# Accumulating three value parts in PSUM: five narrow matmuls for two wide ones, in windowed attention

## The chip, the cores and the metric

The kernel runs on one core of one Trainium2 chip. Its time is device time in microseconds (us), the median of several executions of the same program. One execution was also taken by the hardware profiler, and every row quoted here comes from that one.

## The reference

For each of 8 sequences of 512 tokens with 128 features: a layer norm, then windowed attention with 16 heads of 8 features (each query sees itself and the 63 keys before it), multiplied by the SiLU of a routed feed-forward layer, and added to the input. The attention, cut to its core:

```python
q, k, v = ((x @ W.T).reshape(B, S, H, hd).transpose(0, 2, 1, 3) for W in (Wq, Wk, Wv))
scores = jnp.einsum('bhsd,bhswd->bhsw', q, kw) / hd ** 0.5     # kw, vw: the 64 keys and values of a window
attn = jax.nn.softmax(jnp.where(valid, scores, -jnp.inf), axis=-1)
out = jnp.einsum('bhsw,bhswd->bhsd', attn, vw)
...
x = x + s * silu(ffn(xn))                                        # s = out @ Wo.T
```

The products must be close to float32, so q, k and v are held as sums of bfloat16 parts.

## The kernel before

**Pass 1** (to about 283 us) computes for each sequence (a "batch") the queries, keys and values, splits each into three bfloat16 parts and stores them in DRAM, and computes the feed-forward layer's gate `g_t` in between. The values' tile `v_tok` holds for each token and head 25 columns (`VC`): 8 of part 0, 8 of part 1, 8 of part 2, and a one.

**Pass 2** runs over 8 batches of 8 blocks of 64 queries. Each block is a **step**, and every engine has its own written order of it; steps are software-pipelined, so one step on TensorE handles several blocks at different stages. The rows name instructions by their line:

- SyncE (SP) loads the stacks of parts of q and k for half a batch, a "unit" (`load_stack`, 9 transfers, L283 and L287) and the values (`load_values`, L295), and stores results (`store`, L302). `during` sets its order: the stack load for the next batch's first unit stands behind the store of the last batch's tile 2, which waits for the residual (VectorE, L890) of step 3; the second unit's behind a store that waits for step 7. Every wait holds up all that follows on that queue.
- TensorE's order in a step k is: `scores` of block k (two half groups of a mask product, L1063, and 8 head products, L1065, each), `values` of block k-3, `shift` of block k-1 (32 small matmuls that subtract the row maxima from the scores, L1079), then in even steps the output projection (L1108) or in odd ones a transpose back (L1112), a transpose of normalised rows (L1103), and the transpose of the row maxima of block k (L1072). A score group waits until the exponentials of two blocks earlier have freed its bank (`prob_ok`).
- VectorE: row maxima of both halves (L842), the reciprocal of the denominators (L866), the sum of the value parts (L870), the negated maxima (L849), the normalised output (L877), the high part of the maxima (L855), the gate product (L885, even steps) or the residual (L890, odd steps), the low part (L859), on which the shift waits.
- ScalarE: exponentials of both halves (L594), two copies of transposed output (L611), float16 high parts of the probabilities (L601). GpSimd: the low parts (L461), on which the value matmuls wait (`plo_ok`).

**The values.** For each pair of heads two matmuls with 50 columns, 2 × 25, go to one PSUM tile: the probabilities' high part times all three value parts and the one, and the low part times the same, so each part has its own columns. VectorE then adds the three parts' columns, and multiplies by the reciprocal of the last column.

Of the kernel before, what the change touches and what calls it, by code (L numbers as in the profile page):

```python
# [17 lines left out]
P = 128  # L18
BATCH, SEQ, D = 8, 512, 128
HEADS, HD, WINDOW = 16, 8, 64  # L20
# [15 lines left out]
PAIRS = POS // 2  # L36
PARTS = 3
VC = PARTS * HD + 1
UNIT = SEQ // 2
UNIT_BLOCKS = UNIT // BLK  # L40

# [14 lines left out]
def build(nc, x, wq, wk, wv, wo, gate_k, gate_b, w_gate, w_up, w_down, sw_gate, sw_up, sw_down, out):  # L56
    f32, f32r = mybir.dt.float32, mybir.dt.float32r
    bf16, f16 = mybir.dt.bfloat16, mybir.dt.float16
    ALU, ACT, AX = mybir.AluOpType, mybir.ActivationFunctionType, mybir.AxisListType
# [5 lines left out]
    with ctx:  # L65
        def sb(name, shape, dt):
            return ctx.enter_context(nc.sbuf_tensor(name, shape, dt))

        def sem(name):
            return ctx.enter_context(nc.semaphore(name))  # L70

        def wait(eng, s, v):

            if isinstance(v, int) and v <= 0:
                return
            eng.wait_ge(s, v)
# [42 lines left out]
        rest = [work[:, n * SEQ:(n + 1) * SEQ] for n in range(3)]  # L119
        v_tok = sb("v_tok", [P, TILES, HEADS, VC], bf16)  # L120
# [32 lines left out]
        v_win = [sb(f"v_win{u}", [P, 2, UNIT_BLOCKS // 2, HEADS * VC], bf16) for u in range(2)]  # L153
# [5 lines left out]
        p_hi, p_lo = ([work[:, at + p * SEQ // 2:at + (p + 1) * SEQ // 2].bitcast(f16) for p in range(PBUFS)]  # L159
                      for at in (4 * SEQ, 6 * SEQ))  # L160
        o_t, z_t = (work[:, n * SEQ:(n + 1) * SEQ] for n in range(2))
        y_out = work[:, 2 * SEQ:3 * SEQ].rearrange("p (t d) -> p t d", d=D)
        o_sum = sb("o_sum", [P, HEADS, HD], f32)
        o_rec = sb("o_rec", [P, HEADS], f32)
        o_norm = [sb(f"o_norm{p}", [P, D], f32) for p in range(2)]

# [6 lines left out]
        ps_s, ps_pv, ps_o, ps_mx = bank[0:SBANKS], bank[4:6], bank[6], bank[7]  # L173
# [5 lines left out]
        const_ok, pool_step, dve_step, const_in = (sem(n) for n in ("const_ok", "pool_step", "dve_step", "const_in"))  # L179
# [20 lines left out]
        score_ok, mx_ok, mxt_ok, nmf_ok, nmhi_ok, nm_ok, shift_ok = (sem(n) for n in  # L200
            ("score_ok", "mx_ok", "mxt_ok", "nmf_ok", "nmhi_ok", "nm_ok", "shift_ok"))
        prob_ok, phi_ok, plo_ok, pv_ok = sem("prob_ok"), sem("phi_ok"), sem("plo_ok"), sem("pv_ok")
        osum_ok, orec_ok, onorm_ok, ot_ok, otc_ok = (sem(n) for n in ("osum_ok", "orec_ok", "onorm_ok", "ot_ok", "otc_ok"))
        att_ok, z_ok, zt_ok, y_done = (sem(n) for n in
            ("att_ok", "z_ok", "zt_ok", "y_done"))
        y_stored = [sem(f"y_stored{t}") for t in range(TILES)]
# [6 lines left out]

        def heads_view(ap):
            return ap.rearrange("p (t h d) -> p t h d", t=TILES, h=HEADS)

        def loop(eng, body, n):

# [111 lines left out]
        def _(pool):  # L330
# [14 lines left out]
            then(nc.gpsimd.affine_select(out=tri_g[:, :, :], in_=tri_g[:, :, :], compare_op=ALU.is_gt, fill=0.0, base=0,  # L345
                                         pattern=[[1, GROUPS], [-1, GROUPS]], channel_multiplier=0))
            then(nc.gpsimd.memset(c_tok[:, :, :], 0.0))
            nc.gpsimd.memset(v_tok[:, :, :, VC - 1:VC], 1.0).then_inc(const_ok, 1)
            then(nc.gpsimd.memset(expert_row[:, :, :], 0.0))
            for n in range(PARTS):  # L350
                rows = expert_row[n * CPART:n * CPART + EXPERTS, :, :]
# [54 lines left out]
            def part3(n, b):  # L406
                pool.wait_ge(part2_ok[n], b + 1)
                if n < 2:
                    nc.gpsimd.tensor_tensor(qk_part[n][:, 2, :], rest[n], qk_part[n][:, 1, :], ALU.subtract).then_inc(part3_ok[n], 1)
                else:  # L410
                    nc.gpsimd.tensor_tensor(v_tok[:, :, :, 2 * HD:3 * HD], heads_view(rest[2]), v_tok[:, :, :, HD:2 * HD],
                                            ALU.subtract).then_inc(part3_ok[2], 1)

            def normalise_tokens(b):
# [55 lines left out]
        def _(act):  # L470
# [28 lines left out]
            def part1(n, b, src):  # L499
                act.wait_ge(proj_ok[n], b + 1)  # L500
                wait(act, scr_out[n], 16 * b * (PARTS if n < 2 else 1))
                if n < 2:
                    nc.scalar.activation(qk_part[n][:, 0, :], src[:, :], ACT.Copy,
                                         scale=HD ** -0.5 if n == 0 else 1.0).then_inc(part1_ok[n], 1)
                else:
                    nc.scalar.copy(v_tok[:, :, :, 0:HD], heads_view(src[:, :])).then_inc(part1_ok[n], 1)

            def part2(n, b):
                act.wait_ge(rest_ok[n], b + 1)
                if n < 2:  # L510
                    nc.scalar.copy(qk_part[n][:, 1, :], rest[n]).then_inc(part2_ok[n], 1)
                else:
                    nc.scalar.copy(v_tok[:, :, :, HD:2 * HD], heads_view(rest[2])).then_inc(part2_ok[n], 1)

            def bank_out(f, b, p, src=LOOP_BANKS):

# [108 lines left out]
        def _(dve):  # L625
# [129 lines left out]
            def part_rest(n, b, src):  # L755
                dve.wait_ge(part1_ok[n], b + 1)
                wait(dve, part3_ok[n], b)
                if n == 0:
                    nc.vector.scalar_tensor_tensor(out=rest[n], in0=src[:, :], scalar=HD ** -0.5, in1=qk_part[n][:, 0, :],
                                                   op0=ALU.mult, op1=ALU.subtract).then_inc(rest_ok[n], 1)  # L760
                elif n == 1:
                    nc.vector.tensor_tensor(rest[n], src[:, :], qk_part[n][:, 0, :], ALU.subtract).then_inc(rest_ok[n], 1)
                else:
                    nc.vector.tensor_tensor(heads_view(rest[n]), heads_view(src[:, :]), v_tok[:, :, :, 0:HD], ALU.subtract).then_inc(rest_ok[n], 1)

            def bank_out(f, b, p, src=LOOP_BANKS):

# [94 lines left out]
            def denominator(j, p):  # L862
                wait(dve, onorm_ok, j)
                dve.wait_ge(pv_ok, HALVES * (j + 1))
                o = ps_pv[p][:, 0:HEADS * VC].rearrange("p (h c) -> p h c", c=VC)
                nc.vector.reciprocal(o_rec[:, :], o[:, :, VC - 1]).then_inc(orec_ok, 1)  # L866

            def value_sum(j, p):
                o = ps_pv[p][:, 0:HEADS * VC].rearrange("p (h c) -> p h c", c=VC)
                nc.vector.tensor_reduce(o_sum[:, :, :], o[:, :, 0:PARTS * HD].rearrange("p h (n d) -> p h d n", n=PARTS),  # L870
                                        AX.X, ALU.add).then_inc(osum_ok, 1)

            def normalise(j, p):
                dve.wait_ge(osum_ok, j + 1)
                dve.wait_ge(orec_ok, j + 1)
                wait(dve, ot_ok, j - 1)
                nc.vector.tensor_tensor(o_norm[p][:, :].rearrange("p (h a d) -> p a h d", h=2, d=HD),  # L877
                                        o_sum[:, :, :].rearrange("p (a h) d -> p a h d", h=2),
                                        o_rec[:, :].rearrange("p (a h) -> p a h", h=2).unsqueeze(3).to_broadcast([P, HEADS // 2, 2, HD]),
                                        ALU.mult).then_inc(onorm_ok, 1)  # L880

# [11 lines left out]
            def step(b, k, first=False, tail=False):  # L893

                j = b * BLOCKS + k
                rows = not (first and k < PV_LAG) and not (tail and k >= PV_LAG)
                m, p = j - PV_LAG, (k - PV_LAG) % 2
                if not tail:
                    for h in range(HALVES):
                        row_max(j, k, h)  # L900
                if rows:
                    denominator(m, p)
                    value_sum(m, p)
                if not tail:
                    minus_max(j)
                if rows:
                    normalise(m, p)
                if not tail:
                    max_high(j, k)
                if not (first and k < OUT_LAG) and not (tail and k >= OUT_LAG):  # L910
                    out_b, t = b if k >= OUT_LAG else b - 1, (k - OUT_LAG) % BLOCKS // 2
                    if k % 2 == 0:
                        gated(out_b, t)
                    else:
                        residual(out_b, t)
                if not tail:
                    max_low(j, k)
# [10 lines left out]
        def _(pe):  # L928
# [154 lines left out]
            def values(b, j, m):  # L1083

                u, p = j // UNIT_BLOCKS, j % 2
                if j % UNIT_BLOCKS == 0:
                    pe.wait_ge(v_in[u], 16 * 2 * (b + 1))
                wait(pe, otc_ok, m - 1)
                for h in range(HALVES):
                    at = (j * HALVES + h) % PBUFS  # L1090
                    pe.wait_ge(plo_ok, m * HALVES + h + 1)
                    for pr in range(PAIRS):
                        pos = h * POS + 2 * pr
                        dst = ps_pv[p][:, pos * VC:(pos + 2) * VC]
                        v = v_win[u][:, j % 2, j % UNIT_BLOCKS // 2, pos * VC:(pos + 2) * VC]
                        cols = slice(pr * P, (pr + 1) * P)
                        mm(dst, p_hi[at][:, cols], v, start=True, stop=False)  # L1097
                        last = mm(dst, p_lo[at][:, cols], v, start=False, stop=True)  # L1098
                    last.then_inc(pv_ok, 1)

            def rows_transpose(m, p):
# [70 lines left out]
```

## Time and profile before

| | |
|---|---|
| time, median of 3 runs | 514.09 us (513.29 to 517.48) |
| profiled execution | 517.48 us, of which the span is 515.8 us |
| instructions in the span | 16219 |
| VectorE value sums | 64, of 495 ns each |
| value matmuls | 2 × 512, of 188 and 187 ns each |

The span runs from the first instruction of the program to the last. A busy TensorE is not one at its peak: matmuls are pipelined, so one of 188 ns can start every few tens of ns, and the start times tell more than durations. PEld is TensorE's loading of weights, PE its matmuls, DVE is VectorE, ACT ScalarE, POOL GpSimd, SPq the queue of SyncE. A granted clock of 1.00 is 2.4 GHz, 0.50 is 1.2 GHz.

### The profile page before, as it was taken

What the parts mean: (1) busy time and instruction counts of PE and PEld (TensorE: products, weight loads), DVE (VectorE), ACT (ScalarE), POOL (GpSimd) and SP (SyncE); (2) the same over time, 40 slices, a digit from 0 to 9 for tenths busy, and PEclk for the clock granted to TensorE, in tenths of its full rate; (3) what the DMA queues carried; (4) which work ended last, traced back from release to release, by engine and by line L of the source; (5) the groups of instructions that cost most, each with busy time, mean ns of one, the idle gap of its engine ahead of it and who ended that gap; (6) DMA issues with size and microseconds to landing.
All of it is one profiled execution on the core that took longest, in us unless ns stands there. A gap on an engine that the chain in (4) does not pass through costs nothing.

```text
span 515.8 us, 16219 instructions
## 1 busy us (share of the span) xinstructions
PE 431.0 (84%) x5468; PEld 332.3 (64%) x5468; DVE 424.4 (82%) x1107; ACT 299.9 (58%) x628; POOL 315.7 (61%) x284
## 2 busy tenths in 40 slices
PE   3667787898988989899899998796987979687994
PEld 3455565675756757577666776685776857575773
DVE  6889969968889688898964899887696969688794
ACT  3633554454544545446444787687575858577683
POOL 8678685554635546355455576767375748557473
PEclk9759979989899898979999999999798989899896
DMA  8531101102011020110247356767757485847600
GB/s 184 146 93 32 32 32 32 31 33 62 34 31 31 31 61 32 31 31 33 61 74 139 54 102 115 95 105 97 95 81 123 88 113 95 112 76 104 117 10 22
DMA packets 61597, 37.00 MB, mean 72 GB/s; under 512 B 8384, under 2 KB 61568, under 8 KB 61568
## 3 DMA queue, kind: packets, MB, share of 16 engines
q1 hardware_dynamic: 61568, 36.63, 38.2%
q8 instruction: 15, 0.25, 0.2%
q14 instruction: 14, 0.11, 0.1%
HBM read 24.85 MB, written 11.77 MB: 71 GB/s over the span
## 4 chain that ended last, share of the span: by engine, by line
DVE 31%; PE 22%; issue 12%; DMA 9%; SPq 9%; ACT 1%; DVEq 1%; POOLq 0%; POOL 0%; ACTq 0%
DMA q_stack<-q_scr 9%; DVE mx L842 5%; SPq L287 5%; DVE sil L814 4%; PE bank L933 4%; PE bank L935 4%; PE bank L934 4%; SPq L283 3%; PE bank L1063 2%; PE bank L1065 2%; DVE hid L816 2%; PE bank L1079 2%; DVE c_rest L751 2%; PE bank L1000 1%; DVE e_rank L729 1%
## 5 line engine op out<-in xcount | busy, mean ns | idle before, releaser
L428 POOL TENSOR_TENSOR h_lo<-hid,h_hi 128x512 fp32r<-128x512 f32 x72 | 93.0, 1293 | 102.2 <-ACT h_hi L560 99.8
L842 DVE TRANSPOSE_TENSOR_REDUCE mx<-bank 128x16 f32<-128x512 f32 x128 | 84.7, 697 | 24.9 <-PE bank L1065 23.0
L461 POOL TENSOR_TENSOR work<-hid,work 128x512 f16<-128x512 f32 x64 | 72.9, 1161 | 49.7 <-PE bank L1098 32.3
L461 POOL TENSOR_TENSOR work<-sil,work 128x512 f16<-128x512 f32 x64 | 72.9, 1160 | 29.0 <-PE bank L1098 17.8
L814 DVE TENSOR_TENSOR sil<-sil,bank 128x512 f32<-128x512 f32 x64 | 43.8, 685 | 32.8 <-PE bank L1000 21.6
L1079 PE MATMUL bank<-nm,head_row 128*128 128x32 bf16 x2048 | 62.0, 177 | 6.5 <-DVE nm L859 5.2
L1079 PEld LDWEIGHTS bank<-nm,head_row 128*128 128x128 bf16 x2048 | 56.0, 96 | 9.7 <-DVE nm L859 8.7
L554 ACT ACTIVATE sil<-bank 128x512 f32<-128x512 f32 x72 | 42.9, 596 | 29.9 <-PE bank L935 29.7
L1065 PEld LDWEIGHTS bank<-q_stack,k_stack 128*128 128x128 bf16 x1024 | 48.5, 102 | 17.6 <-issue 3.9
L594 ACT ACTIVATE hid<-bank 128x512 f32<-128x512 f32 x64 | 34.7, 595 | 40.4 <-PE bank L1079 40.2
L560 ACT CAST h_hi<-hid 128x512 fp32r<-128x512 f32 x72 | 44.3, 616 | 23.0 <-DVE hid L816 21.7
L1065 PE MATMUL bank<-q_stack,k_stack 128*128 128x64 bf16 x1024 | 54.0, 198 | 0.0
L933 PE MATMUL bank<-xt_hi,gate_hi 128*128 128x512 f32 x72 | 33.6, 467 | 20.0 <-DVE hid L816 17.7
L816 DVE TENSOR_TENSOR hid<-sil,bank 128x512 f32<-128x512 f32 x64 | 44.0, 687 | 2.2
L1063 PE MATMUL bank<-ident_q,mask_t 128*128 128x512 bf16 x112 | 43.8, 391 | 1.0 <-DMA q_stack<-q_scr 1.0
L594 ACT ACTIVATE sil<-bank 128x512 f32<-128x512 f32 x64 | 34.7, 595 | 15.8 <-PE bank L1079 14.9
L1097 PE MATMUL bank<-v_win,work 128*128 128x50 bf16 x512 | 36.8, 188 | 3.1 <-POOL work L461 1.9
L933 PE MATMUL bank<-h_hi,dn_hi 128*128 128x512 f32 x72 | 37.1, 516 | 0.5 <-POOL h_lo L428 0.5
L601 ACT CAST work<-hid 128x512 f16<-128x512 f32 x64 | 36.4, 616 | 0.8
L601 ACT CAST work<-sil 128x512 f16<-128x512 f32 x64 | 36.4, 616 | 0.7
L1098 PE MATMUL bank<-v_win,work 128*128 128x50 bf16 x512 | 36.4, 187 | 0.0
L1097 PEld LDWEIGHTS bank<-v_win,work 128*128 128x128 f16 x512 | 31.1, 98 | 3.9 <-ACT work L611 3.1
(165 smaller groups left out, 1142.6 us busy)
## 6 DMA issues: line engine op xcount, KB each, us to landing
v_win<-v_scr SPq DMA_DIRECT2D x32, 200.0 KB, 4.2
q_stack<-q_scr SPq DMA_DIRECT2D x96, 64.0 KB
k_stack<-k_scr SPq DMA_DIRECT2D x16, 240.0 KB
v_scr<-v_tok SPq DMA_DIRECT2D x8, 400.0 KB, 2.7
q_scr<-qk_part SPq DMA_DIRECT2D x24, 128.0 KB, 2.5
k_scr<-qk_part SPq DMA_DIRECT2D x24, 128.0 KB, 2.3
k_stack<-k_scr SPq DMA_DIRECT2D x16, 160.0 KB
x_all<-in_L_attn_x SPq DMA_DIRECT2D x8, 256.0 KB, 4.4
```

What stands on the lines that cost most here:

```text
L428: nc.gpsimd.tensor_tensor(h_lo[h][:, :], hid[h][:, :], h_hi[h][:, :].bitcast(f32), ALU.subtract).then_inc(hlo_ok, 1)
L461: nc.gpsimd.tensor_tensor(p_lo[k], prob[k][:, :], p_hi[k], ALU.subtract).then_inc(plo_ok, 1)
L594: nc.scalar.activation(prob[at][:, :], ps_s[at][:, :], ACT.Exp).then_inc(prob_ok, 1)
L601: nc.scalar.copy(p_hi[at], prob[at][:, :]).then_inc(phi_ok, 1)
L814: nc.vector.tensor_tensor(sil[k % 2][:, :], sil[k % 2][:, :], ps_u[k % 2][:, :], ALU.mult).then_inc(su_ok, 1)
L816: nc.vector.tensor_tensor(h, sil[k % 2][:, :], ps_c[k % 2][:, :], ALU.mult).then_inc(hid_ok, 1)
L842: nc.vector.tensor_reduce(mx[k % 2][:, h * 2 * POS:(h + 1) * 2 * POS], ps_s[(k * HALVES + h) % SBANKS][:, :].rearrange("p (n q) -> p n q", ...
L933: mm(dst, a_hi, b_hi, start=start, stop=False)
L1063: mm(dst[:, :], mask[:, :], ident_q[:, :, :].rearrange("r h q -> r (h q)"), start=True, stop=True)
L1065: last = mm(dst[:, pos * BLK:(pos + 1) * BLK], k_stack[u][:, head, at:at + 2 * BLK], q_stack[u][:, head, at:at + BLK], start=False, stop=T ...
L1079: last = mm(ps_s[(k * HALVES + h) % SBANKS][:, cols], head_row[:, h * 2 * POS + row, :], nm[k % 2][:, :], start=False, stop=True, skip_gro ...
L1097: mm(dst, p_hi[at][:, cols], v, start=True, stop=False)
```

## The change

The one moves from the last column of a head's 25 to column 8, behind part 0, so that a head's columns are: part 0 (0 to 7), the one (8), part 1 (9 to 16), part 2 (17 to 24). A head's output has 9 columns (`OC`) in place of 25. Per head pair there are now five matmuls, all into the same 18 output columns: high probabilities times part 0 and the one (18 columns), times part 1 (2 × 8, which leave out every ninth output column), times part 2, then low probabilities times part 0 and the one, and times part 1. The product of the low probabilities with part 2 is no longer computed. VectorE's sum and its signal are gone, and the normalised output reads PSUM directly. The tile sizes in DRAM and the transfers are unchanged.

```diff
 VC = PARTS * HD + 1
+OC = HD + 1
+PART_AT = (0, OC, OC + HD)
 UNIT = SEQ // 2
...
             return ap.rearrange("p (t h d) -> p t h d", t=TILES, h=HEADS)
+
+        def v_part(n):
+            return v_tok[:, :, :, PART_AT[n]:PART_AT[n] + HD]
...
             then(nc.gpsimd.memset(c_tok[:, :, :], 0.0))
-            nc.gpsimd.memset(v_tok[:, :, :, VC - 1:VC], 1.0).then_inc(const_ok, 1)
+            nc.gpsimd.memset(v_tok[:, :, :, HD:OC], 1.0).then_inc(const_ok, 1)
             then(nc.gpsimd.memset(expert_row[:, :, :], 0.0))
...
                 dve.wait_ge(pv_ok, HALVES * (j + 1))
-                o = ps_pv[p][:, 0:HEADS * VC].rearrange("p (h c) -> p h c", c=VC)
-                nc.vector.reciprocal(o_rec[:, :], o[:, :, VC - 1]).then_inc(orec_ok, 1)
-
-            def value_sum(j, p):
-                o = ps_pv[p][:, 0:HEADS * VC].rearrange("p (h c) -> p h c", c=VC)
-                nc.vector.tensor_reduce(o_sum[:, :, :], o[:, :, 0:PARTS * HD].rearrange("p h (n d) -> p h d n", n=PARTS),
-                                        AX.X, ALU.add).then_inc(osum_ok, 1)
+                o = ps_pv[p][:, 0:HEADS * OC].rearrange("p (h c) -> p h c", c=OC)
+                nc.vector.reciprocal(o_rec[:, :], o[:, :, HD]).then_inc(orec_ok, 1)
 
             def normalise(j, p):
-                dve.wait_ge(osum_ok, j + 1)
                 dve.wait_ge(orec_ok, j + 1)
                 wait(dve, ot_ok, j - 1)
+                o = ps_pv[p][:, 0:HEADS * OC].rearrange("p (a h c) -> p a h c", h=2, c=OC)
                 nc.vector.tensor_tensor(o_norm[p][:, :].rearrange("p (h a d) -> p a h d", h=2, d=HD),
-                                        o_sum[:, :, :].rearrange("p (a h) d -> p a h d", h=2),
+                                        o[:, :, :, 0:HD],
                                         o_rec[:, :].rearrange("p (a h) -> p a h", h=2).unsqueeze(3).to_broadcast([P, HEADS // 2, 2, HD]),
...
                     denominator(m, p)
-                    value_sum(m, p)
                 if not tail:
...
                         pos = h * POS + 2 * pr
-                        dst = ps_pv[p][:, pos * VC:(pos + 2) * VC]
-                        v = v_win[u][:, j % 2, j % UNIT_BLOCKS // 2, pos * VC:(pos + 2) * VC]
+                        dst = ps_pv[p][:, pos * OC:(pos + 2) * OC].rearrange("p (h c) -> p h c", c=OC)
+                        v = v_win[u][:, j % 2, j % UNIT_BLOCKS // 2, pos * VC:(pos + 2) * VC].rearrange("p (h c) -> p h c", c=VC)
                         cols = slice(pr * P, (pr + 1) * P)
-                        mm(dst, p_hi[at][:, cols], v, start=True, stop=False)
-                        last = mm(dst, p_lo[at][:, cols], v, start=False, stop=True)
+                        mm(dst, p_hi[at][:, cols], v[:, :, 0:OC], start=True, stop=False, skip_group_check=True)
+                        mm(dst[:, :, 0:HD], p_hi[at][:, cols], v[:, :, PART_AT[1]:PART_AT[2]], start=False, stop=False, skip_group_check=True)
+                        mm(dst[:, :, 0:HD], p_hi[at][:, cols], v[:, :, PART_AT[2]:VC], start=False, stop=False, skip_group_check=True)
+                        mm(dst, p_lo[at][:, cols], v[:, :, 0:OC], start=False, stop=False, skip_group_check=True)
+                        last = mm(dst[:, :, 0:HD], p_lo[at][:, cols], v[:, :, PART_AT[1]:PART_AT[2]], start=False, stop=True, skip_group_check=True)
                     last.then_inc(pv_ok, 1)
 
             def rows_transpose(m, p):
```

The copies and differences that fill `v_tok` in pass 1 (L411, L506, L513, L764) write to the new column places and are otherwise as before.

On TensorE, in a middle step of pass 2, from the second score group (bank of scores; `mask_t` the window's mask, `v_win` the loaded values, `work` the probabilities) to the shift, before:

```order
L1063 MATMUL bank<-ident_q,mask_t 128x512 [waits prob_ok]
L1065 MATMUL bank<-q_stack,k_stack 128x64 x8
L1097 MATMUL bank<-v_win,work 128x50 [waits plo_ok,otc_ok]
L1098 MATMUL bank<-v_win,work 128x50
...
L1079 MATMUL bank<-nm,head_row 128x32 [waits nm_ok]
L1079 MATMUL bank<-nm,head_row 128x32 x31
```

and with the change:

```order
L1061 MATMUL bank<-ident_q,mask_t 128x512 [waits prob_ok]
L1063 MATMUL bank<-q_stack,k_stack 128x64 x8
L1089 ISA [waits otc_ok]
L1095 MATMUL bank<-v_win,work 128x18 [waits plo_ok]
L1096 MATMUL bank<-v_win,work 128x2x8
L1097 MATMUL bank<-v_win,work 128x2x8
L1098 MATMUL bank<-v_win,work 128x18
L1099 MATMUL bank<-v_win,work 128x2x8
...
L1077 MATMUL bank<-nm,head_row 128x32 [waits nm_ok]
L1077 MATMUL bank<-nm,head_row 128x32 x31
```

The pair of L1097 and L1098 stands eight times in a step, four for each half; the group of five, L1095 to L1099, eight times as well. So 40 matmuls stand between scores and shift where 16 stood, and nothing else moved.

On VectorE in the same step, from the row maxima of the second half (`mx`) to the low part of the negated maxima (`nm`), before:

```order
L842 TENSOR_REDUCE mx<-bank 128x16 [waits score_ok]
...
L866 RECIPROCAL o_rec<-bank 128x16 [waits pv_ok]
L870 TENSOR_REDUCE o_sum<-bank 128x128
...
L849 TENSOR_REDUCE nm_f<-bank 32x32 [waits mxt_ok]
...
L877 TENSOR_TENSOR o_norm<-o_sum,o_rec 128x8x2x8 [waits ot_ok]
...
L855 CAST nm<-nm_f 32x32 [waits shift_ok]
...
L859 TENSOR_TENSOR nm<-nm_f,nm 32x32 [waits nmhi_ok]
```

and with the change:

```order
L846 TENSOR_REDUCE mx<-bank 128x16 [waits score_ok]
...
L870 RECIPROCAL o_rec<-bank 128x16 [waits pv_ok]
...
L853 TENSOR_REDUCE nm_f<-bank 32x32 [waits mxt_ok]
...
L876 TENSOR_TENSOR o_norm<-bank,o_rec 128x8x2x8 [waits ot_ok]
...
L859 CAST nm<-nm_f 32x32 [waits shift_ok]
...
L863 TENSOR_TENSOR nm<-nm_f,nm 32x32 [waits nmhi_ok]
```

The sum `o_sum` is gone, and `o_norm` is made from the PSUM bank; the order of the rest is the same.

## Rows read from the trace of the kernel before

**Rows 1.** The page's first part: busy time, share, instructions of each engine.

```profile
PE 431.0 (84%) x5468; PEld 332.3 (64%) x5468; DVE 424.4 (82%) x1107; ACT 299.9 (58%) x628; POOL 315.7 (61%) x284
```

**Rows 2.** Busy time by stretch of pass 2: length, engines, granted clock, DMA share, GB/s.

```profile
283.60:304.60 21.00, 19.65 (x467) 15.50 (x466) 18.48 (x52) 16.79 (x35) 13.44 (x13) 1.00 0.46 79
304.60:333.10 28.50, 22.65 (x557) 18.39 (x557) 26.30 (x78) 21.61 (x53) 19.62 (x18) 1.00 0.66 102
...
448.00:477.60 29.60, 24.43 (x556) 19.94 (x556) 24.34 (x72) 20.25 (x48) 18.13 (x16) 0.90 0.62 94
477.60:504.00 26.40, 24.87 (x595) 20.34 (x596) 23.88 (x74) 20.13 (x48) 16.75 (x16) 0.94 0.34 59
```

**Rows 3.** VectorE in order of time, one middle step: start, length, line, operation.

```profile
404.18 0.49 DVE L870 TENSOR_REDUCE o_sum<-bank 128x128 f32<-128x384 f32 x1
404.60 0.26 DVE L849 TENSOR_REDUCE nm_f<-bank 32x32 f32<-32x128 f32 x1
...
405.23 0.27 DVE L890 TENSOR_TENSOR work<-bank,x_all 128x128 f32<-128x128 f32 x1
405.53 0.18 DVE L859 TENSOR_TENSOR nm<-nm_f,nm 32x32 bf16<-32x32 f32 x1
405.75 1.31 DVE L842 TRANSPOSE_TENSOR_REDUCE mx<-bank 128x16 f32<-128x512 f32 x2
```

**Rows 4.** TensorE's matmuls in order of time, the same step.

```profile
404.17 0.28 PE L1072 MATMUL bank<-ident,mx 128*32 128x128 f32 x1
404.29 0.38 PE L1063 MATMUL bank<-ident_q,mask_t 128*128 128x512 bf16 x1
...
404.74 0.38 PE L1063 MATMUL bank<-ident_q,mask_t 128*128 128x512 bf16 x1
...
405.19 0.19 PE L1097 MATMUL bank<-v_win,work 128*128 128x50 bf16 x1
...
405.58 0.18 PE L1098 MATMUL bank<-v_win,work 128*128 128x50 bf16 x1
405.77 0.96 PE L1079 MATMUL bank<-nm,head_row 128*128 128x32 bf16 x32
...
407.12 0.28 PE L1072 MATMUL bank<-ident,mx 128*32 128x128 f32 x1
```

**Rows 5.** ScalarE in order of time: the two exponentials behind that shift.

```profile
406.45 1.08 ACT L594 ACTIVATE hid<-bank 128x512 f32<-128x512 f32 x2 [0.39 <-PE bank L1079]
```

**Rows 6.** The chain of waits from a store to the next batch's first scores.

```profile
405.67 0.37 SPq L302
...
412.86 6.67 DMA q_stack<-q_scr
...
419.66 0.61 PE bank L1063
```

**Rows 7.** TensorE in order of time at a batch's start, idle time in brackets.

```profile
391.70 0.49 PE L1063 MATMUL bank<-ident_q,mask_first 128*128 128x512 bf16 x1 [3.09 <-DMA q_stack<-q_scr]
...
393.28 0.23 PE L1097 MATMUL bank<-v_win,work 128*128 128x50 bf16 x1
...
393.92 0.22 PE L1098 MATMUL bank<-v_win,work 128*128 128x50 bf16 x1
393.96 1.03 PE L1079 MATMUL bank<-nm,head_row 128*128 128x32 bf16 x32
```

**Rows 8.** Busy time of single steps: length, PE, PEld, DVE, ACT, POOL, granted clock.

```profile
391.70:395.60 3.90, 3.90 (x71) 3.43 (x72) 2.05 (x4) 0.92 (x2) 0.42 (x1) 0.56 0.82 121
...
401.40:404.30 2.90, 2.79 (x71) 2.23 (x71) 2.84 (x10) 2.51 (x7) 2.24 (x3) 1.00 0.51 141
```

**Rows 9.** Groups by line in pass 2: busy us, mean ns, idle before.

```profile
L859 DVE TENSOR_TENSOR nm<-nm_f,nm 32x32 bf16<-32x32 f32 x64 | 15.4, 241 | 2.1
```

**Rows 10.** The chain of waits in the first batch: row maxima.

```profile
284.27 1.32 DVE mx L842 x2
...
291.68 1.31 DVE mx L842 x2
```

More of the change, by code:

```diff
@@ L162, in build @@
         y_out = work[:, 2 * SEQ:3 * SEQ].rearrange("p (t d) -> p t d", d=D)
-        o_sum = sb("o_sum", [P, HEADS, HD], f32)
         o_rec = sb("o_rec", [P, HEADS], f32)
@@ L202, in build @@
         prob_ok, phi_ok, plo_ok, pv_ok = sem("prob_ok"), sem("phi_ok"), sem("plo_ok"), sem("pv_ok")
-        osum_ok, orec_ok, onorm_ok, ot_ok, otc_ok = (sem(n) for n in ("osum_ok", "orec_ok", "onorm_ok", "ot_ok", "otc_ok"))
+        orec_ok, onorm_ok, ot_ok, otc_ok = (sem(n) for n in ("orec_ok", "onorm_ok", "ot_ok", "otc_ok"))
         att_ok, z_ok, zt_ok, y_done = (sem(n) for n in
@@ L410, in part3 @@
                 else:
-                    nc.gpsimd.tensor_tensor(v_tok[:, :, :, 2 * HD:3 * HD], heads_view(rest[2]), v_tok[:, :, :, HD:2 * HD],
+                    nc.gpsimd.tensor_tensor(v_part(2), heads_view(rest[2]), v_part(1),
                                             ALU.subtract).then_inc(part3_ok[2], 1)
@@ L505, in part1 @@
                 else:
-                    nc.scalar.copy(v_tok[:, :, :, 0:HD], heads_view(src[:, :])).then_inc(part1_ok[n], 1)
+                    nc.scalar.copy(v_part(0), heads_view(src[:, :])).then_inc(part1_ok[n], 1)
             def part2(n, b):
@@ L512, in part2 @@
                 else:
-                    nc.scalar.copy(v_tok[:, :, :, HD:2 * HD], heads_view(rest[2])).then_inc(part2_ok[n], 1)
+                    nc.scalar.copy(v_part(1), heads_view(rest[2])).then_inc(part2_ok[n], 1)
             def bank_out(f, b, p, src=LOOP_BANKS):
@@ L763, in part_rest @@
                 else:
-                    nc.vector.tensor_tensor(heads_view(rest[n]), heads_view(src[:, :]), v_tok[:, :, :, 0:HD], ALU.subtract).then_inc(rest_ok[n], 1)
+                    nc.vector.tensor_tensor(heads_view(rest[n]), heads_view(src[:, :]), v_part(0), ALU.subtract).then_inc(rest_ok[n], 1)
             def bank_out(f, b, p, src=LOOP_BANKS):
```

## The prediction

> **What bounds the kernel now.** I read the page's shares first: TensorE is busy 84% and VectorE 82% of the span, and there are as many weight loads as matmuls, 5468 each [rows 1]. Neither share names a limit, so I went to the busy times by stretch. The change touches pass 2 only, from 283.6 us on. There the first batch takes 21.0 us, the next six take 173.0 us (304.6 to 477.6; the first 28.5, the last 29.6), and the last one 26.4 us before its tail [rows 2].
>
> Next the order of time inside one middle step. On VectorE [rows 3] an operation starts as the one before it ends, or sooner: the value sum at 404.18 (0.49 us), the negated maxima at 404.60, the residual at 405.23 (0.27), the low part at 405.53 (0.18), the next two row maxima at 405.75. VectorE therefore sets this step. On TensorE [rows 4] it runs from the maximum transpose at 404.17 to the next at 407.12, 2.95 us; the step before it took 2.90 [rows 8], and I use 2.92. In it two masked score groups start at 404.29 and 404.74, 16 value matmuls between 405.19 and 405.58, and 32 shift matmuls wait until 405.77 for VectorE's low part. So TensorE has gaps, but small ones: about 0.15 us ahead of the shift and 0.2 us or more ahead of the transpose: a step without any wait would be 2.95 - 0.36, about 2.6 us.
>
> Then the chain of waits between batches [rows 6]. The loads of the next batch's stacks are issued behind a store that waits for the residual of step 3; from that store at 405.67 to the next batch's first scores at 419.66 are 14.0 us, of which the last landing is 6.67. Four steps last 11.7 us, so TensorE stands idle at each new batch; ahead of the scores at 391.70 for 3.09 us [rows 7], and then runs a stretch at a granted clock of 0.56 [rows 8], for the most part the lower level of 1.2 GHz. So in six batches the end is set by how long the first scores take to the residual of step 3, plus a constant 14.0 us; a delay in steps 4 to 7 comes out of the idle time.
>
> **What the change costs and saves, part by part.**
>
> *More matmuls.* A step has 16 value matmuls before and 40 after. The 16 start 26 ns apart (0.39 us over 15), although each has 50 columns; the 32 shift matmuls, of 32 columns, start 25 ns apart (0.96 less one matmul's 0.18, over 31), the same [rows 4]. So a fixed price for each matmul with its load is what binds below some 50 columns, and narrowing to 18 or 16 saves nothing. I take 25.6 ns: 40 of them are 1.02 us instead of 0.41, and TensorE gets 0.61 us more in each step. Bounds: below, a price that falls with the columns, 17/50 of 25.6 ns or 8.7; above, twice the price, 51 ns, because no matmul of this kernel writes an output with holes in it, as three of the new five do. I take 25.6, since the 32-column row is nearest in size.
>
> *The value sum.* It goes from VectorE. The negated maxima started 0.43 us after the transpose; the transpose takes 0.28 [rows 3, 4], so 0.15 us of that was the sum and comes back. The product with the reciprocal reads PSUM instead, at no price that I count: VectorE will have time. The new part offsets in the value tile (9 and 17 for 8 and 16) change addresses in pass 1 and no count; nothing.
>
> *The new loop.* With VectorE earlier and TensorE later, the shift no longer waits for the low part. Then the next wait is the one of the second score group for the exponentials that free its bank. From the shift's start at 405.77 the exponentials start at 406.45 and take 1.08 us for the two [rows 5], so they end 1.76 us later. A signal takes 0.06 us (low part 405.53 plus 0.18, shift 405.77). Second score group to first value matmul 0.45 (404.74 to 405.19), last value matmul to shift 0.04 (393.92 to 393.96, where the shift did not wait [rows 7]). That is 2.31 us plus the value matmuls: 2.31 + 0.41 = 2.72 before, hidden below VectorE's 2.92; 2.31 + 1.02 = 3.33 after. TensorE's work alone gives nearly that: 2.6 without waits, plus 0.61, is 3.2. So a step goes from 2.92 to 3.33, by 0.41.
>
> *What of it reaches the end.* First batch: three steps have no values; row maxima of step 0 and step 3 start at 284.27 and 291.68 [rows 10], which leaves 13.6 us or 2.72 us a step for the other five. 5 × (3.33 - 2.72) = +3.1. Six batches that loads bind: step 0 runs at the low clock, where 16 value matmuls took 0.68 us [rows 7] and 40 at 27 ns (the shift's spacing there) take 1.08, +0.40; steps 1 and 2, +0.82; from the scores of step 3 to its residual +0.41 less 0.10 that VectorE is quicker, +0.31. Together 1.53, six times: +9.2. Steps 4 to 7 lengthen by 1.6 us and are covered by the 3.09 us of idle time; where that is shorter the cover nearly goes, but not wholly. Last batch: nothing is loaded ahead, 0.40 + 7 × 0.41 = +3.3. Tail: the last values get 0.3 us longer and lose a 0.49 us sum; nothing. Some of VectorE's low parts are slow: the mean of 64 is 241 ns where one takes 180 [rows 3, 9], 3.9 us in all, on the path as VectorE sets the step. With VectorE no longer setting it, I take half of that back, -2.0.
>
> Sum: 3.1 + 9.2 + 3.3 - 2.0 = **+13.6 us**. The profiled execution took 517.48 us (515.8 of span and 1.7 around it) and would take 531.1. It is the slowest of the three runs, 3.4 above the median, which I put down to no part of pass 2; the forecast for the median is 514.1 + 13.6 = **527.7 us**. A change of less than 1%, about 5 us, can't be told from none.
>
> **Rivals.**
>
> *TensorE has the room.* Its weight loads are busy 2.23 of 2.90 us in a middle step [rows 8], so 0.67 us are free of loads and 0.61 would just go in. Against it: the two gaps in its order of time add up to only 0.36 [rows 4], since long mask products run there without a load. If it holds, steps stay at 2.9 and the time is **514**. The Trainium skill (Perfetto Trace Analysis, Identifying the Most-Contended Engine) asks that TensorE's headroom be judged by the busy share of its weight loads, not of its matmuls; by that rule the change is free, and the two gaps of this trace, 0.36 us, contradict it.
>
> *Holes in the output are paid.* If the two runs of eight, in the output and in the values, double the price to 51 ns, a step is 2.31 + 2.04 = 4.35, eight are 34.8 us, and the loads hide behind them: 5 × 1.63 + (6 × 34.8 - 173.0) + 8 × 1.43 = 55, **569**. For it speaks only that no such matmul is in this trace. Against it: 16 columns would have to take longer than the 25.6 ns in which 50 pass now, three times as long for each column. The Trainium skill (PSUM — Partial Sum Buffer, Specifications) says that any non-contiguous access pattern slows matmuls significantly; it speaks against the change, and no row here shows such a pattern.
>
> *Narrow matmuls are cheap* (the other side). At 8.7 ns, 40 cost 0.35 us, less than the 16 now; VectorE still binds and wins its 0.15 us: 0.15 × (5 + 6 × 4 + 8) = 5.6, **508.5**. The same comes if the three successive matmuls with the same weights share one load; equal counts of loads and matmuls [rows 1] speak against that, the 32-column spacing against the first. It decides below (2.92 - 2.31) / 40 = 15 ns a matmul.
>
> *Loads hide it.* If the loads' start did not move with step 3, only the first and last batch would pay: 3.1 + 3.3 = 6.4, less 0.5 of VectorE's, **520**. The store ahead of the loads [rows 6] speaks against it.
>
> *The clock falls.* If smaller matmuls let TensorE drop to 1.2 GHz in the middle of batches, a step is the 3.9 us of the low-clock stretch [rows 8] plus 0.40: 5 × 1.6 + (6 × 34.4 - 173.0) + 8 × 1.4 = 53, **567**. The 32-column shift ran at full clock in these steps, which speaks against.
>
> **How the numbers follow.** Forecast 0.68, room 0.07, holes 0.07, cheap 0.04, loads 0.09, clock 0.05. The forecast's own range is a step of 3.2 to 3.5: with 37 steps that count in full, 522 to 534, and 3 more on each side for the slow low parts, for idle time used up and for the runs' own spread (513.3 to 517.5). The range of 8 in 10 takes in the loads case as well: 518.5 to 539. Slower by over 1% (above 519.2): 0.66 + 0.06 + 0.07 + 0.05 = 0.84. Within 1%: 0.05 + 0.03 + 0.02 = 0.10. Faster: 0.04 of the cheap case and 0.02 of the room case, 0.06.
>
> **What would show it.** 40 value matmuls a step some 25 ns apart, over about 1.0 us; the shift directly behind the last of them; TensorE's mask product waiting for the exponentials; VectorE idle ahead of the row maxima or the transpose's result; steps of 3.3 us; idle time at a new batch down by some 1.5 us while batches last 1.5 us longer. Wrong would be a spacing under 15 or over 30 ns, a shift that still waits for the low part, or batches that keep their length.

## The result and the profile after

The changed kernel takes 581.5 us (median of 12 runs, 567.7 to 591.3), the kernel before 515.8 (12 runs beside it, 511.9 to 519.2). The ratio is 1.106, with a 95% interval of 1.099 to 1.113; it rests on the undisturbed runs, the changed kernel's three from 567.7 to 572.0, and so is lower than that of the medians. Forecast were 527.7 us and a range of 518.5 to 539.0. The direction was right. The size was missed by more than 40 us, for a reason that no part of the prediction named.

The changed kernel's page, its shares and transfers of code, against [rows 1]:

```profile
span 579.2 us, 19218 instructions
PE 469.8 (81%) x7004; PEld 373.1 (64%) x7004; DVE 397.7 (69%) x1043; ACT 300.2 (52%) x628; POOL 315.4 (54%) x284
...
q8 instruction: 63, 1.03, 0.9%
```

VectorE is busy 27 us less, TensorE has 1536 more matmuls with their loads (24 × 64), and yet its busy share fell. The last line is from the part on transfers (queue, count, MB, share): 63 transfers of code, where the page of before has this line:

```profile
q8 instruction: 15, 0.25, 0.2%
```

One middle step on TensorE, in order of time, to be read beside [rows 4]:

```profile
439.80 0.27 PE L1070 MATMUL bank<-ident,mx 128*32 128x128 f32 x1
...
440.39 0.39 PE L1061 MATMUL bank<-ident_q,mask_t 128*128 128x512 bf16 x1
...
440.85 0.17 PE L1095 MATMUL bank<-v_win,work 128*128 128x18 bf16 x1
440.88 0.17 PE L1096 MATMUL bank<-v_win,work 128*128 128x16 bf16 x1
...
441.84 0.17 PE L1099 MATMUL bank<-v_win,work 128*128 128x16 bf16 x1
441.87 0.95 PE L1077 MATMUL bank<-nm,head_row 128*128 128x32 bf16 x32
...
442.92 0.27 PE L1070 MATMUL bank<-ident,mx 128*32 128x128 f32 x1
```

The 40 value matmuls start over 0.99 us, 25.4 ns apart, holes or not; the shift stands 0.03 us behind the last one. From transpose to transpose are 3.12 us here and 3.44 in the next step, 3.28 on average. On VectorE the negated maxima now wait for TensorE (idle time and its cause in brackets), where in [rows 3] they followed the sum at once:

```profile
440.11 0.28 DVE L853 TENSOR_REDUCE nm_f<-bank 32x32 f32<-32x128 f32 x1 [1.01 <-PE bank L1070]
```

So inside a step the kernel does what was forecast. Between batches it does not. TensorE's waits from batch 1 to the last one (who waited for whom: us in total, times, the longest), of the changed kernel and then of the kernel before:

```profile
PE bank L1061 <- issue: 45.7, 5, 10.5
PE bank L1095 <- issue: 9.1, 5, 2.8
PE bank L1061 <- DMA q_stack<-q_scr: 2.8, 3, 1.1
```

```profile
PE bank L1063 <- DMA q_stack<-q_scr: 21.8, 7, 4.8
```

"issue" is a wait with no event behind it. In order of time, at the end of batch 4 and in the middle of batch 5 (of each pair of rows, the first is TensorE's last matmul before the gap, the second the one that waited):

```profile
449.55 0.27 PE L1070 MATMUL bank<-ident,mx 128*32 128x128 f32 x1
458.13 0.60 PE L1061 MATMUL bank<-ident_q,mask_first 128*128 128x512 bf16 x1 [8.31 <-issue]
...
481.21 0.17 PE L1099 MATMUL bank<-v_win,work 128*128 128x16 bf16 x1
483.30 0.18 PE L1095 MATMUL bank<-v_win,work 128*128 128x18 bf16 x1 [1.92 <-issue]
```

The first gap lies where the loop over batches jumps back; in [rows 7] a load was waited for there, 3.09 us. The second gap lies in a run of equal matmuls that wait for nobody. By stretch (length, busy PE, PEld, DVE, ACT, POOL, granted clock, DMA share, GB/s), against [rows 2]:

```profile
392.40:422.60 30.20, 28.46 (x749) 24.29 (x750) 19.88 (x63) 19.12 (x47) 15.94 (x14) 0.90 0.44 75
422.60:458.10 35.50, 26.25 (x748) 22.80 (x748) 20.19 (x66) 21.25 (x50) 20.51 (x18) 0.93 0.63 99
458.10:497.90 39.80, 29.36 (x749) 25.02 (x750) 20.18 (x64) 20.37 (x48) 18.19 (x16) 0.80 0.48 76
```

The six batches from 1 to 6 take 228.2 us, 173.0 before. Of these 55 us the waits at the jump explain 26 (five of 8.3 to 10.5 and one of 0.7, against 20.8 us of load waits in the same places), the gaps inside batches 9, the longer step 17 (48 × 0.36); some 3 us are left, which may be the lower granted clock behind the gaps; no run separates it.

**What the gaps wait for** shows in the transfers of code. TensorE's queue holds 1178 entries (instructions) a batch before: 556 matmuls, 556 loads of weights, 66 others. After, it holds 1562. Counted from the traces, transfers of 16 KB of code that start in each batch from 0 to 7: before 4, 4, 0, 0, 0, 0, 0, 1 (the last one after 504 us); after 4, 9, 9, 6, 3, 9, 9, 8. The loop's body used to be fetched once and stayed; now it is fetched in nearly every turn. The one jump without a long wait, at 422.57, has no such transfer between those at 418.1 and 449.5 us. The gaps and the transfers also agree in time: each of the ten waits marked issue (0.6 us or more, pass 2) ends 2.9 to 3.7 us after a 16 KB transfer has started. At each of the five long ones two transfers start within 1 us, a third follows 4.3 to 7.0 us behind the second, and TensorE goes on only after the third.

### The profile page after: what moved, and what is told of

Same layout as the page of the kernel before. It is cut to its first block, busy times and chain, and to the rows that moved or that the text cites. A ratio compares the mean times of both kernels' runs of the same rounds, so it can differ in the third digit from the quotient of the medians.

```text
span 579.2 us, 19218 instructions
## 1 busy us (share of the span) xinstructions
PE 469.8 (81%) x7004; PEld 373.1 (64%) x7004; DVE 397.7 (69%) x1043; ACT 300.2 (52%) x628; POOL 315.4 (54%) x284
## 4 chain that ended last, share of the span: by engine, by line
PE 44%; DVE 20%; issue 16%; DMA 2%; ACT 2%; SPq 2%; POOL 0%; DVEq 0%; POOLq 0%; ACTq 0%
PE bank L1077 7%; PE bank L1061 6%; PE bank L1063 5%; DVE sil L818 4%; PE bank L931 4%; PE bank L933 3%; PE bank L932 3%; DMA q_stack<-q_scr 2%; PE bank L1095 2%; PE bank L1099 2%; PE bank L1097 2%; PE bank L1096 2%; PE bank L1098 2%; PE bank L1109 2%; DVE hid L820 2%
## 5 line engine op out<-in xcount | busy, mean ns | idle before, releaser
L1095 PE MATMUL bank<-v_win,work 128*128 128x18 bf16 x512 | 69.0, 173 | 11.2 <-issue 9.1
L1099 PE MATMUL bank<-v_win,work 128*128 128x16 bf16 x512 | 68.4, 172 | 0.4 <-issue 0.3
L1097 PE MATMUL bank<-v_win,work 128*128 128x16 bf16 x512 | 68.4, 172 | 0.0
L1098 PE MATMUL bank<-v_win,work 128*128 128x18 bf16 x512 | 68.4, 172 | 0.0
L1096 PE MATMUL bank<-v_win,work 128*128 128x16 bf16 x512 | 68.4, 172 | 0.0
L1063 PEld LDWEIGHTS bank<-q_stack,k_stack 128*128 128x128 bf16 x1024 | 51.8, 104 | 19.3 <-issue 6.5
L1095 PEld LDWEIGHTS bank<-v_win,work 128*128 128x128 f16 x512 | 49.9, 98 | 12.7 <-issue 9.5
L1063 PE MATMUL bank<-q_stack,k_stack 128*128 128x64 bf16 x1024 | 55.9, 202 | 0.0
L853 DVE TENSOR_REDUCE nm_f<-bank 32x32 f32<-32x128 f32 x64 | 17.8, 279 | 55.1 <-PE bank L1070 55.1
L1096 PEld LDWEIGHTS bank<-v_win,work 128*128 128x128 f16 x512 | 50.0, 98 | 0.0
L1099 PEld LDWEIGHTS bank<-v_win,work 128*128 128x128 f16 x512 | 49.5, 97 | 0.6 <-issue 0.6
```

Of the source, the lines that this page charges most:

```text
L1063: last = mm(dst[:, pos * BLK:(pos + 1) * BLK], k_stack[u][:, head, at:at + 2 * BLK], q_stack[u][:, head, at:at + BLK], start=False, stop=T ...
L1095: mm(dst, p_hi[at][:, cols], v[:, :, 0:OC], start=True, stop=False, skip_group_check=True)
L1096: mm(dst[:, :, 0:HD], p_hi[at][:, cols], v[:, :, PART_AT[1]:PART_AT[2]], start=False, stop=False, skip_group_check=True)
L1097: mm(dst[:, :, 0:HD], p_hi[at][:, cols], v[:, :, PART_AT[2]:VC], start=False, stop=False, skip_group_check=True)
L1098: mm(dst, p_lo[at][:, cols], v[:, :, 0:OC], start=False, stop=False, skip_group_check=True)
L1099: last = mm(dst[:, :, 0:HD], p_lo[at][:, cols], v[:, :, PART_AT[1]:PART_AT[2]], start=False, stop=True, skip_group_check=True)
```

## The experiments

Theory **CODE**: the body of TensorE's loop has grown past what stays in its store of instructions, and the time is lost in fetching it. Rivals: **NARROW**, that the matmuls themselves or the clock cost it; and, run by run, some that fit a part of it. Each run's ratio is to runs of the kernel before taken beside it, whose median was 516.0 us for e1 to e4, 516.4 for e5 to e8 and 511.7 for e9 and e10.

### The loop written out

```diff
-            with pe.Fori(1, BATCH) as b:
+            for b in range(1, BATCH):
                 for k in range(BLOCKS):
                     step(b, k)
```

of the changed kernel (e1) and of the kernel before (e2).

> The changed kernel with TensorE's loop over batches 1 to 7 written out as straight code; the same matmuls in the same order. Theory CODE: in the changed kernel the loop's body (1562 entries of TensorE's queue per batch, 1178 before) is fetched anew at each turn, and the 8 to 11 us of idle at the loop's branch and the 2 to 3 us inside a batch are waits for those fetches. Straight code is fetched ahead, so the idle stretches marked issue go (47.7 us now, under 8 then) and the time falls to what the step of 3.3 us gives: 527 us (519 to 535). Theory NARROW: the five narrow matmuls themselves, or the clock that falls with them, cost the time; it stays at 565 to 585 us.

> The kernel before with the same loop written out. CODE: its body of 1178 entries was kept from turn to turn (no fetch of code between 348 and 504 us), so nothing is gained at the branch, and the new fetches run ahead: 514 us within 1% (510 to 520), with some 35 more fetches of 16 KB. NARROW says the same, 514. If writing out code costs or gains something by itself, this run shows how much, and e1 is read against it.

Measured: e1 **527.5 us** (520.4 to 534.7, 4 runs; ratio 1.019, 1.004 to 1.034), e2 **512.9 us** (10 runs; 0.996, 0.991 to 1.002). The same matmuls in the same order, only without the jump (and 44 other entries a batch of the loop's own), and 54 of the 66 us between the medians are gone; the ratio falls from 1.106 to 1.019. e2 shows that writing out by itself gains nothing clear of noise. e1's waits, same view:

```profile
PEld bank L1077 <- issue: 8.6, 6, 2.5
...
PE bank L1061 <- DMA q_stack<-q_scr: 7.7, 6, 2.6
```

TensorE waits for loads again, mostly at the batches' starts, and less than before (7.7 us against 21.8), as forecast. NARROW falls. Waits for code are left inside the batches: six of 0.8 to 2.5 us, 10 us in all where under 8 were expected, with 53 transfers, six a batch. A turn of the changed loop with its nine thus fetches three more than its body takes. e2 has 41 transfers, 26 more than before where some 35 were expected.

### Fewer matmuls, shorter body

From the five matmuls e3 takes away the last one and e4 the last low one and the third high one; e6 is e3 in the second half of a step only. They leave out a part of the sum, as their expectations say. The edit of e4, which has that of e3 in it (without the first line taken away):

```diff
-                        mm(dst[:, :, 0:HD], p_hi[at][:, cols], v[:, :, PART_AT[2]:VC], start=False, stop=False, skip_group_check=True)
-                        mm(dst, p_lo[at][:, cols], v[:, :, 0:OC], start=False, stop=False, skip_group_check=True)
-                        last = mm(dst[:, :, 0:HD], p_lo[at][:, cols], v[:, :, PART_AT[1]:PART_AT[2]], start=False, stop=True, skip_group_check=True)
+                        last = mm(dst, p_lo[at][:, cols], v[:, :, 0:OC], start=False, stop=True, skip_group_check=True)
```

and that of e6:

```diff
-                        mm(dst, p_lo[at][:, cols], v[:, :, 0:OC], start=False, stop=False, skip_group_check=True)
-                        last = mm(dst[:, :, 0:HD], p_lo[at][:, cols], v[:, :, PART_AT[1]:PART_AT[2]], start=False, stop=True, skip_group_check=True)
+                        last = mm(dst, p_lo[at][:, cols], v[:, :, 0:OC], start=False, stop=(h == 1), skip_group_check=True)
+                        if h == 0:
+                            last = mm(dst[:, :, 0:HD], p_lo[at][:, cols], v[:, :, PART_AT[1]:PART_AT[2]], start=False, stop=True, skip_group_check=True)
```

> The changed kernel with four matmuls a head pair in place of five: the product of the low probabilities with value part 1 is left out, so the sum of products is shorter. 32 value matmuls a step, a body of 1434 entries. CODE: the step is 2.31 + 32 x 0.0256 = 3.13 us; if the body is kept, 514 + 0.21 x 37 = 522 us (515 to 530) and the fetches stop after the second batch; if it isn't, the waits at the branch stay and the time is 560 to 575. NARROW: the excess of 66 us is shared by 24 added matmuls, so 16 of them leave 44: 558 us, without a jump.

> As e3 with three matmuls: part 2 with the high probabilities is left out as well. 24 value matmuls a step, a body of 1306 entries. CODE: the step is 2.31 + 0.61 = 2.92 us; kept, the time is that of the kernel before, 514 us (508 to 519); not kept, 550 to 565. NARROW: a third of the excess, 22 us, so 536 us.

> The changed kernel with five matmuls a head pair in the first half of the heads and four in the second (the low probabilities times part 1 left out there): 36 a step, a body of 1498 entries, between the 1434 that were kept and the 1562 that were not. CODE says a jump, and not which side: kept, the step is 3.2 us and the time 519 to 526 us, with 15 to 20 fetches of 16 KB; not kept, 560 us or more with some 60. Rival GRADUAL: half way between 518.5 and 581, 545 to 555 us.

| matmuls a step | entries a batch | 16 KB transfers in pass 2, by batch | time, us | ratio to before |
|---|---|---|---|---|
| 16 (before) | 1178 | 4, 4, 0, 0, 0, 0, 0, 1 | 515.8 | 1 |
| 24 (e4) | 1306 | 4, 5, 0, 0, 0, 0, 0, 1 | 512.3 | 0.995 (0.990 to 1.001) |
| 32 (e3) | 1434 | 4, 6, 0, 0, 0, 0, 0, 1 | 518.5 | 1.009 (1.003 to 1.014) |
| 36 (e6) | 1498 | 4, 6, 0, 0, 0, 0, 0, 1 | 522.3 (4 runs) | no interval |
| 40 (the change) | 1562 | 4, 9, 9, 6, 3, 9, 9, 8 | 581.5 | 1.106 (1.099 to 1.113) |

The page of e6, with four value matmuls fewer in a step than the change:

```profile
q8 instruction: 17, 0.28, 0.3%
```

From 24 to 36 matmuls the time rises by 10 us, about what 12 matmuls of 25.4 ns make in 37 steps (11 us, an estimate); from 36 to 40 by 59. The time jumps at a length of the code between 1498 and 1562 entries, and that decides against GRADUAL and NARROW. Where the loop lies in the code was not varied, so that its length decides, and not how the blocks of 16 KB fall on it, is argued from these lengths and e5, not shown by itself.

The Trainium skill (Runtime: NRT & Kernel Launch, Instruction fetch mechanics) says that TensorE's store holds 2048 instructions as a queue that is refilled in blocks of 256 (16 KiB), and that a taken branch whose target is not in the current window of two such blocks waits for a fetch. The runs agree on the wait and on the block: e1's straight code, 1518 entries a batch, takes six transfers of 16 KB, 253 entries each. They differ on the window, as bodies of 1178 to 1498 entries, over four blocks long, jumped back without a transfer; and a loop's body is lost well below 2048, between 1498 and 1562 entries.

### A long body without narrow matmuls

The kernel before, with two batches in the body of TensorE's loop:

```diff
-            with pe.Fori(1, BATCH) as b:
-                for k in range(BLOCKS):
-                    step(b, k)
+            for k in range(BLOCKS):
+                step(1, k)
+            with pe.Fori(1, BATCH // 2) as i:
+                for n in range(2):
+                    for k in range(BLOCKS):
+                        step(i * 2 + n, k)
```

> The kernel before, every matmul as it was, but TensorE's loop in pass 2 holds two batches in its body: batch 1 stands as straight code ahead of it, then three turns of 2356 entries. Theory CODE: a body of that length is not kept, so code is fetched through all of pass 2 and the two branches back cost 8 to 11 us of issue wait where 3 to 4 us of load wait stood: 10 to 16 us more than before, 524 to 531 us, with no narrow matmul in the kernel. Rival SIZE OF WORK (what counts is the added matmuls in the turn, not its length in code): 514 us within 1%.

Measured: **525.1 us** (ratio 1.024, 1.013 to 1.035), with 46 transfers of code. So a long body costs time without any narrow matmul, and SIZE OF WORK falls. But the expectation missed how. TensorE's waits of e5 over pass 2, and then its longest wait at a jump and inside a batch:

```profile
PEld bank L1063 <- issue: 18.4, 6, 4.1
...
PE bank L1065 <- DMA q_stack<-q_scr: 11.6, 5, 3.8
PE bank L1065 <- issue: 9.5, 9, 4.1
```

```profile
387.42 0.10 PEld L1063 LDWEIGHTS bank<-ident_q,mask_first 128*128 128x128 bf16 x1 [4.07 <-issue]
...
393.51 0.16 PEld L1079 LDWEIGHTS bank<-nm,head_row 128*128 128x128 bf16 x3 [3.19 <-issue]
```

The first row counts six batch starts. Four of them wait for a load, as the matmuls' own row below it says, and only the two jumps for code: 4.1 and 3.9 us, hardly more than the load waits that stood there (3.1 and 3.9). The loss lies in the batches behind the first jump: batch 4 takes 33.7 us in place of 28.0, with the second wait above in it, and batch 5 takes 30.9 in place of 28.3, with another of 2.0. At both jumps TensorE goes on some 3 us after the last of two transfers, where the changed kernel goes on only after a third. Why it needs the third one there, and why that one starts so late, stays open.

### The loads asked for earlier

The prediction took the load behind the residual as the limit of six batches. e7 moves it, in the kernel before, and e8 in e4:

```diff
                     store(b - 1, 1)
                     load_values(b, 1, b * HB)
-                    store(b - 1, 2)
                 if not last:
                     load_stack(b + 1, 0, b * HB + HB // 2)
                 if not first:
+                    store(b - 1, 2)
                     store(b - 1, 3)
                 if not last:
                     load_values(b + 1, 0, b * HB + HB // 2)
-                store(b, 0)
-                if not last:
                     load_stack(b + 1, 1, (b + 1) * HB)
+                store(b, 0)
```

> The kernel before with two moves in SyncE's order: the stack load of the next batch's first unit goes ahead of the store of tile 2, that of the second unit ahead of the store of tile 0. Theory LOADS (the term of the prediction): the first scores of a batch wait for a load that is issued behind the residual of step 3, some 3.2 us after the scores that free the stack; moved ahead, 3 us of the 3.1 to 3.8 us of idle at each of seven batches go: 495 us (490 to 502). Rival QUEUE: the transfers themselves take the time, whenever they are asked for, or a later load takes over: 508 to 514 us.

> Three matmuls a head pair as in e4 (low probabilities times part 1 and high ones times part 2 left out) and SyncE's order as in e7. If both effects are apart: 512 less what e7 gains, 493 us (487 to 500). If the loads no longer wait, TensorE's step of 2.9 us is what is left, 8 x 2.9 = 23.2 us a batch, and the three-matmul form should gain a few us over e7 only if VectorE bound e7's steps; QUEUE: 508 to 512.

Measured: e7 **490.1 us** (ratio 0.955, 0.945 to 0.964), e8 **489.3 us** (0.951, 0.940 to 0.962). A batch of e7, its length and clock:

```profile
404.30:427.90 23.60, 22.18 (x548) 18.44 (x556) 22.74 (x73) 20.09 (x49) 18.05 (x17) 1.00 0.71 120
```

Eight steps of 2.95 us and no wait for a load, at full clock throughout; the pause ahead of a batch, behind which the clock was 0.56 [rows 8], is gone. That term of the prediction holds for the kernel before. e7 and e8 cannot be told from each other: with three matmuls a batch takes 23.5 us against 23.6. Both are faster than the kernel before and than the changed one.

### Code or queue, and the price of the matmuls alone

The same order of loads in the changed kernel, as it is (e9) and with the loop written out (e10); the diffs are those above.

> The changed kernel, its loop as it is, with SyncE's order as in e7. Are the 8 to 11 us at the branch a wait for code, or for code that has to queue behind the stack loads that land at the same time? CODE: the fetches are asked for at the branch itself, whatever the loads do; the waits stay at 8 us or more at most branches and the time at 560 us or more (8 x 3.3 + 8 = 34 us a batch, six of them 206, where e7 has 145: 490 + 61 = 551, plus 10 for waits inside batches and the low clock). Rival CONTENTION: with the loads done earlier a fetch lands in about 1 us, the wait at a branch falls to 2 to 3 us, and the time to 515 to 530 us.

> The changed kernel with the loop written out (e1) and SyncE's order as in e7: what do five matmuls cost where neither code nor loads cover them? By the prediction's step of 3.33 us (3.28 in the trace of the change) against 2.95: e7's 490 us plus 8 x 0.35 in seven batches, 5 x 0.6 in the first: 490 + 19.6 + 3 = 513 us (506 to 519). If loads had not covered steps 4 to 7 in e1, the difference between e1 and e10 would be that between before and e7, 25 us: 502 us.

e9 takes **574.3 us** (ratio 1.126, 1.108 to 1.145), and its waits at the jump are no shorter: five of six, 8.0 to 10.9 us, among them

```profile
488.68 0.10 PEld L1060 LDWEIGHTS bank<-ident_q,mask_first 128*128 128x128 bf16 x1 [10.88 <-issue]
...
528.36 0.11 PEld L1060 LDWEIGHTS bank<-ident_q,mask_first 128*128 128x128 bf16 x1 [10.35 <-issue]
```

So the stack loads are not what makes them long, and CONTENTION falls; CODE's 560 or more holds, though its own sum of 561 was 13 us short. e10 takes **523.8 us** (1.024, 1.009 to 1.040) and missed its 506 to 519. Its trace shows why in part:

```profile
PEld bank L1076 <- issue: 7.1, 6, 2.3
PEld bank L1060 <- issue: 5.3, 16, 0.4
...
PE bank L1097 <- issue: 3.5, 2, 2.2
```

Steps without a wait are 3.12 and 3.44 to 3.48 us, as in the changed kernel; most steps with a wait for code, and those behind them, are 4 to 5.7. Nine such waits make 13 us; with the 23 us expected for the matmuls that is 36, and e10 and e7 lie 34 apart. e10 is no faster than e1 (1.024 against 1.019): it no longer waits for loads, 7.7 us in e1, but 13 us for code where e1 has 10, and the intervals overlap. In e1 and e10 alike each of these waits ends 2.7 to 3.5 us after a 16 KB transfer has started, and that transfer starts only 0.7 to 2.2 us before TensorE stands still. Why straight code asks for it no earlier is not explained.

## Why the prediction was wrong, point by point

- **More matmuls: right.** 25.6 ns each were forecast and 25.4 measured; 18 and 16 columns, and outputs with holes, cost what 50 columns did. The rival of the holes, which gave 569 us, came near the measured time by luck: 0.99 us for 40 matmuls refutes its price of 51 ns, and at this size does not bear out the sentence of the Trainium skill that the prediction quotes for it.
- **The value sum: right.** The negated maxima start 0.31 us behind the transpose (439.80 to 440.11), 0.43 before. The slow low parts, of which the prediction took half back, are gone altogether: the longest takes 183 ns, before 1166.
- **The new loop: right.** 3.33 us forecast, 3.28 measured. The shift no longer waits for VectorE; the mask product waits for the exponentials 25 times in the trace, 9.6 us in all. Nearly all of these waits stand ahead of the first score group of every other step, where the forecast had the second group of each step; steps alternate between 3.12 and 3.44 us.
- **What of it reaches the end: wrong, here.** The step "six batches that loads bind" took it that nothing but the load could hold up a batch's start, and that the added 384 entries a batch cost TensorE only their 25.6 ns pairs. The loop's body passed the length that stays in the store, and at five of six jumps the code came later than the load: 8.3 to 10.5 us. The term is missing from the sum, not mis-sized, and no rival stood for it. e1, which takes the jump away, measures 527.5 us against the 527.7 forecast, but that agreement is partly luck: 10 us of e1 are waits for code, and its ratio of 1.019 (1.004 to 1.034) allows anything from 2 to 18 us more than before. The sum of 13.6 us is compatible with that and not tested any closer.
- **Loads bind: right** for the kernel before, by e7: the ratio of 0.955 is some 23 us (26 between the medians), where 21.8 us were waited for loads. In the changed kernel the same move gained nothing (e9 beside the change, e10 beside e1).
- **TensorE has the room: refuted** by the step, 3.28 us and not 2.9; e1's time alone would not decide it, as its waits for code are in it. The Trainium skill (Perfetto Trace Analysis, Identifying the Most-Contended Engine) judges TensorE's headroom by the work it does against its peak and by the busy share of its weight loads. Read by the second alone, 0.67 us free of loads would have taken 0.61 us more; this step grew by 0.36, with long mask products and a wait on ScalarE in its loop.
- **Clock falls: not as a cause.** The granted clock is 0.80 to 0.93 over whole batches after, 0.90 to 1.00 before, but from 398.4 to 449.5 us, where no long gap stands, it is 1.00 with 40 narrow matmuls in every step.

What could have been seen ahead: the page's line of code transfers, 15 of 16 KB, none of them between 331 and 504 us, says that six turns ran from a body that had stayed, of 1178 entries. The change makes it 1562. That line was the place to ask whether it would still stay.

## What to carry to other kernels

When instructions are added inside a loop, count the entries of that engine's queue in the loop's body, and look in the trace whether the body is fetched once or in every turn; TensorE's matmuls count twice, with their loads of weights. Past the limit (here between 1498 and 1562 entries) the loss is out of proportion to the work added: four more matmuls in a step cost 59 us. And look first at what a batch's start waits for: asking for the load ahead of a store that waits was worth some 23 us in the kernel before, while e4, which takes the 32 us of value sums from VectorE for eight more matmuls a step, gained nothing clear of noise.

## What the runs showed of the hardware that was not expected

- A body of TensorE's loop of 1498 entries stays in its store, one of 1562 does not; a jump back then mostly waits 8.0 to 10.9 us, with the stack loads asked for earlier (e9) as without. With a body of 2356 entries (e5) it waited 4 us.
- A wait for code ends some 3 us after a transfer of 16 KB has started: 2.7 to 3.7 us at all 25 such waits of 0.6 us or more in the changed kernel, e1 and e10.
- Not every jump waits: one in the changed kernel's profile cost 0.7 us, with no transfer of code from 4 us ahead of it until that turn's end. The number of such turns may be what spreads its runs over 567.7 to 591.3 us; that was not tried.
- Straight code is not free of such waits: 0.7 to 2.5 us, six times in pass 2 of e1 and nine in e10; most are followed by a stretch at a granted clock of 0.50.
- A matmul with its load starts every 25.4 ns with 16 or 18 columns, every 26 with 50, and an output or operand in two runs of 8 does not change that.
